# Splitting the product with the reciprocal denominators between VectorE and ScalarE in a linear-attention query stage

## What was changed

VectorE's product with the reciprocal denominators covers heads 0 to 9. For heads 10 to 15, VectorE writes the reciprocals times EPS_KERN into the row of `kst` that this batch no longer needs, and ScalarE computes `qf * rden + rden * EPS_KERN` head by head, at the end of its body, for the tile two steps back. `qn_ready` counts two events a tile; the new semaphore `qn_scaled` counts ScalarE's. TensorE waits for it before the second four transposes.

```diff
+        NORM = 10
             def offset(n, u):
...
-                wait_free(dve, qn_ready, n, depth=3)
+                wait_free(dve, qn_ready, n, per=2, depth=3)
+                wait_free(dve, qn_scaled, n, depth=3)
             def normalise(n):
...
-                wait_free(dve, qn_ready, n, depth=1)
+                wait_free(dve, qn_ready, n, per=2, depth=1)
+                wait_free(dve, qn_scaled, n, depth=1)
                 nc.vector.tensor_reduce(den[:], wsum[:], AX.X, ADD).then_inc(den_ready, 1)
                 dve.wait_ge(den_ready, n + 1)
                 nc.vector.reciprocal(den[:], den[:]).then_inc(rden_ready, 1)
                 dve.wait_ge(rden_ready, n + 1)
+                nc.vector.tensor_scalar(kst[:, n // JT, :], den[:], EPS_KERN, None, MUL).then_inc(qn_ready, 1)
                 wait_free(dve, qn_turned, n, per=2)
-                nc.vector.scalar_tensor_tensor(qn[:, n % 2, :].rearrange("p (h m) -> p h m", m=M),
-                                               qf[:, n % 3, :].rearrange("p (h m) -> p h m", m=M), EPS_KERN,
-                                               bc(den[:], 2, M), ADD, MUL).then_inc(qn_ready, 1)
+                nc.vector.scalar_tensor_tensor(qn[:, n % 2, 0:NORM * M].rearrange("p (h m) -> p h m", m=M),
+                                               qf[:, n % 3, 0:NORM * M].rearrange("p (h m) -> p h m", m=M), EPS_KERN,
+                                               bc(den[:, 0:NORM], 2, M), ADD, MUL).then_inc(qn_ready, 1)
...
+            def scale_heads(n):
+
+                act.wait_ge(qn_ready, 2 * n + 1)
+                wait_free(act, qn_turned, n, per=2)
+                for h in range(NORM, HEADS):
+                    cols = slice(h * M, (h + 1) * M)
+                    last = nc.scalar.activation(qn[:, n % 2, cols], qf[:, n % 3, cols], ACT.Identity, bias=kst[:, n // JT, h:h + 1],
+                                                scale=den[:, h:h + 1])
+                last.then_inc(qn_scaled, 1)
...
                 if inside(it, TILES):
                     exp(it, 1)
+                if inside(it - 2, TILES):
+                    scale_heads(it - 2)
...
-                    pe.wait_ge(qn_ready, n + 1)
+                    pe.wait_ge(qn_ready, 2 * n + 2)
                     for u in range(2):
+                        if u:
+                            pe.wait_ge(qn_scaled, n + 1)
                         wait_free(pe, qn_kept, 2 * n + u)
```

More of the change, by code:

```diff
@@ L878, in queries_phase @@
             t.sem(n) for n in ("gs_ready", "kv_ready", "kv_kept", "out_ready", "out_kept"))
+        qn_scaled = t.sem("qn_scaled")
         x1_stats, x1_agg, x1_variance, x1_deviation = (t.sem(n) for n in ("x1_stats", "x1_agg", "x1_variance", "x1_deviation"))
```

## The computation

```python
qf  = ratio * (exp(q @ proj - diag - max) + EPS_KERN)
kv  = einsum('bnhm,bnhd->bhmd', kf, v)
num = einsum('bnhm,bhmd->bnhd', qf, kv)
den = einsum('bnhm,bhm->bnh', qf, sum(kf, axis=1))
attn = num / den[..., None]
attn_out = einsum('bnhd,hdo->bno', attn, Wo)
```

## Baseline

| | |
|---|---|
| time, median of 3 runs | 700.87 us (699.05 to 700.89) |
| the profiled execution's own time | 701.33 us |
| its span (core 4, the slowest) | 699.1 us (cores: 692.3 to 699.1) |
| busy, share of the span | PE 87%, DVE 74%, ACT 55%, POOL 66% |
| `qry_qn` product, VectorE L952, 128x1024 | x32, 1624 ns each, first start 229.1 us, last 449.9 us |
| `qry_off` sum, VectorE L936 | x64, 422 ns each |

### Profiler output for the unedited kernel

The page is one execution under the profiler, slowest core; times in us unless marked ns, Lnnn a source line. Parts: engine busy times, 40 slices in busy tenths (PEclk is TensorE's granted clock), DMA queues, the critical chain, the costliest instruction groups (busy, mean ns, idle before and its releaser), DMA issues. The chain is left out here.

```text
span 698.8 us, 12826 instructions; the slowest of 8 cores (692.3 to 699.1 us)
## 1 busy us (share of the span) xinstructions
PE 610.7 (87%) x4103; PEld 474.8 (68%) x4103; DVE 520.0 (74%) x1489; ACT 380.9 (55%) x736; POOL 458.9 (66%) x564
## 2 busy tenths in 40 slices
PE   5999899999997899999999999759999988846667
PEld 5755565555545687888778787749899977514567
DVE  3777777777745898888898888637888762589964
ACT  3676667667653556556565556436677743123321
POOL 3366756665643889999999999712777541347770
PEclk9999999999999999999999999968999999655555
DMA  8200000000002111111111110040000000000000
GB/s 220 77 1 1 2 0 2 2 0 1 2 0 65 32 30 33 61 31 31 31 52 42 31 32 31 1 136 1 1 1 1 2 1 1 1 0 1 5 5 9
DMA packets 12438, 17.13 MB, mean 25 GB/s; under 512 B 1954, under 2 KB 9044, under 8 KB 12244
## 3 DMA queue, kind: packets, MB, share of 16 engines
q1 hardware_dynamic: 12372, 16.32, 8.2%
HBM read 15.92 MB, written 0.33 MB: 23 GB/s over the span
## 5 line engine op out<-in xcount | busy, mean ns | idle before, releaser
L1007 POOL TENSOR_TENSOR qry_weigh<-qry_qf,qry_ksb 128x512 f32<-128x512 f32 x64 | 96.6, 1510 | 0.2 <-POOL qry_wsum L1011 0.2
L1052 ACT ACTIVATE qry_qf<-qry_qf 128x512 f32<-128x512 f32 x64 | 40.2, 628 | 86.6 <-DVE qry_qf L940 86.6
L516 POOL TENSOR_TENSOR key_half<-key_sq 128x256 f32<-128x256 f32 x64 | 46.3, 729 | 33.5 <-ACT key_sq L751 32.7
L1158 PEld LDWEIGHTS qry_pO<-w_G,qry_qnT 128*128 128x128 f32 x512 | 63.5, 196 | 6.8 <-ACT qry_qnT L1076 4.3
L1158 PE MATMUL qry_pO<-w_G,qry_qnT 128*128 128x128 f32 x512 | 64.2, 280 | 3.6 <-ACT qry_qnT L1076 3.6
L1011 POOL TENSOR_TENSOR qry_wsum<-qry_weigh 128x256 f32<-128x256 f32 x64 | 60.7, 948 | 5.0
L652 PE MATMUL key_pG<-key_arg,w_h 128*128 128x512 f32 x128 | 61.7, 607 | 1.7 <-ACT key_arg L757 1.7
L999 POOL TENSOR_TENSOR qry_shift<-qry_sq 128x256 f32<-128x256 f32 x64 | 47.0, 734 | 21.4 <-ACT qry_sq L1046 11.4
L366 DVE TENSOR_REDUCE key_rmax<-key_pD 128x1 f32<-128x512 f32 x64 | 43.9, 686 | 22.5 <-PE key_pD L88 22.5
L952 DVE SCALAR_TENSOR_TENSOR qry_qn<-qry_qf,qry_den 128x1024 f32<-128x1024 f32 x32 | 52.0, 1624 | 1.1
L383 DVE TENSOR_TENSOR key_arg<-key_pD,key_diag 128x512 f32<-128x512 f32 x64 | 44.2, 691 | 2.2
(11 more groups left out here) (316 smaller groups left out, 1831.4 us busy)
## 6 DMA issues: line engine op xcount, KB each, us to landing
qry_ksb<-ks_rows SPq DMA_DIRECT2D x16, 512.0 KB, 4.5
w_wq<-in_L_ffn_w_q SPq DMA_DIRECT2D x1, 1024.0 KB, 9.9
w_x<-in_L_attn_x SPq DMA_DIRECT2D x1, 768.0 KB, 11.4
w_G<-in_L_attn_Wk SPq DMA_DIRECT2D x1, 512.0 KB, 4.4
w_G<-in_L_attn_Wq SPq DMA_DIRECT2D x1, 512.0 KB, 6.7
w_G<-in_L_attn_Wv SPq DMA_DIRECT2D x1, 512.0 KB, 10.7
w_G<-in_L_attn_Wo SPq DMA_DIRECT2D x1, 512.0 KB, 12.6
w_down<-in_L_ffn_down_embed SPq DMA_DIRECT2D x1, 512.0 KB, 8.1
```

Of the source, the lines that this page charges most:

```text
L516: nc.gpsimd.tensor_tensor(half[:, u, :, :], heads[:, :, 0:DH // 2], heads[:, :, DH // 2:DH], ADD).then_inc(sq_halved, 1)
L1007: nc.gpsimd.tensor_tensor(weigh[:, cols], qf[:, n % 3, cols], ksb[:, b % 2, cols], MUL).then_inc(weighed, 1)
L1158: last = nc.tensor.matmul(pO[:, 0, 0:D], qnT[:, p, :], kv[:, b, p, :], start=(p == 0), stop=(p == PAIRS - 1))
```

## A guess before measuring

The query stage (7.1 us a tile) was taken as bound by a ring through all engines, none simply full. Scalings of 2.1 us less 0.8 given back made +1.3 us a tile, +40 us: 741 us, 8 in 10 between 716 and 770.

## Measured

Run time went up by 8.2%.

The changed kernel takes 757.54 us (median of 4 runs, 757.02 to 758.85) where the kernel before takes 700.88 us in the same comparison: ratio 1.0816, 95% interval 1.080 to 1.0832. It is slower by 57 us. The forecast was 741 us, in a range of 716 to 770. In some executions the cores of one die are granted less clock and take some per cent longer: the ratios leave these out, the medians do not.

What follows compares the result with a forecast made beforehand.

Steps and rivals of the forecast that it cites:

- a ring through all engines: Query stage: a cycle of exp, square, halvings, weighing, offset sum and subtraction sets the tile period; 6.25 us plus hand-overs and waits.
- It enters the ring whole: Between the second exp and the next tile's first square: the scalings' full 2.1 us goes into the tile period.
- The size of the scalings, 2.1 us: Six added ScalarE operations a tile: estimated 0.43 us each at 64 columns, neighbours overlapping by some 0.1 us.
- It also holds back TensorE: TensorE's second half of transposes, next key-value product and next projection wait for the scalings; no separate size given.
- VectorE's product leaves the stretch in which GpSimd weighs, which gives back 0.8 us: Query stage: weighing takes up to 2.3 us beside VectorE's product, otherwise 1.3; 0.8 us a tile given back.
- The strongest way to the other side: Rival: 0.2 us scalings mostly in ScalarE's idle time before exps, VectorE relief 0.3 us a tile; 691 us; faster 0.05.

## Afterwards

### Why the prediction was right, and where a term missed

**Main cause.** Six ScalarE operations, 2.08 us a tile, were put between the second exp and the next tile's first square, while transposes on TensorE and the next denominators on VectorE wait for their end as well. That place is in a ring through all engines, so their length goes into every tile: 7.12 us became 9.01. Moved to the place where ScalarE idles ahead of the first exp, the same operations gave 696.1 us (ratio to the kernel before 0.990), against 757.5 us. Replaced in place by one of 0.69 us, which gives all six heads the factors of one, they gave 709.3 us. Both are shown by runs.

**The parts of the loss.** Tiles that hold no matmul at a lower clock (undisturbed tiles, in the mean of a pair) took 7.18 us in the kernel before, 6.86 with VectorE doing ten heads and nobody the other six, 7.46 with 0.69 us of scaling in the place of the change, and 8.84 with 2.08 us. So VectorE's relief gives back 0.32 us, the first 0.69 us of scaling cost 0.60, and the 1.39 us more cost 1.38. On the slowest core the average of all tiles is 9.01 us instead of 8.84, because 8 tiles that hold matmuls at the lower clock took 0.7 to 1.0 us longer each.

**"It enters the ring whole."** Right: 1.98 us of 2.08. The rival reading was that the scalings fit the time in which ScalarE idles. They do fit it: in the kernel with the scalings moved, ScalarE is busy 32.85 of 36 us and the kernel is faster than before. The share of busy time did not decide, the place in the order did.

**The size of the scalings, 2.1 us.** Right: 2.08 us for six, 427 ns each. The Trainium skill, "ScalarE: Activation LUTs", section "What ACT_TABLE_LOAD costs", gives 186 ns + 0.833 ns a column, 93 ns more for each per-partition operand and 93 ns of overlap between neighbours; an estimate from that page is 425 ns for one and 2.09 us for six. The trace agrees.

**"It also holds back TensorE."** Right, and nearly as long as the path over the square and GpSimd. With two buffers for the reciprocals, so that VectorE no longer waits for the scalings themselves, an undisturbed tile took 8.55 us; with TensorE's transposes freed as well 8.49; with the next square put ahead of the scalings instead 8.65. So opening either path alone gained nothing.

**"VectorE's product leaves the stretch in which GpSimd weighs, which gives back 0.8 us."** This step failed: the product got shorter, but it did not leave. In each of the two kernels every one of the 29 products after the first few tiles (from 236 to 440 us before, to 500 us now) overlaps a weighing or a fold of GpSimd, and that one is stretched. First the kernel before, then the changed one:

```profile
408.99 1.35 DVE L952 SCALAR_TENSOR_TENSOR qry_qn<-qry_qf,qry_den 128x1024 f32<-128x1024 f32 x1
...
409.22 2.25 POOL L1007 TENSOR_TENSOR qry_weigh<-qry_qf,qry_ksb 128x512 f32<-128x512 f32 x1
```

```profile
402.54 0.82 DVE L957 SCALAR_TENSOR_TENSOR qry_qn<-qry_qf,qry_den 128x640 f32<-128x640 f32 x1
402.55 1.95 POOL L1012 TENSOR_TENSOR qry_weigh<-qry_qf,qry_ksb 128x512 f32<-128x512 f32 x1
```

In turn it is a weighing (1.28 us when alone, 2.25 before, 1.95 now) and a fold (0.73 alone, 1.60 before, 1.27 now). In the groups' means that is 2 x (59 + 89) ns = 0.3 us a tile, and the kernel with VectorE's part alone, 692.0 us, gives 0.32 to 0.35. So the tile grew by 1.9 us and not by 1.3: nearly 0.5 us of the difference is this term.

**What the prediction didn't name.** The lower clock of some matmuls is the other 0.2 us a tile, about 7 us of the slowest core's stage; the forecast put it at nothing. And VectorE's next reduction waits for the scalings too, as the reciprocals have one buffer. With two buffers the kernel took 744.1 us instead of 757.5, so 13 us depend on it. An undisturbed tile gets 0.3 us shorter (8.55 instead of 8.84), about 9 us in all, which is part of the 1.98 and not a sum on top of it; that the rest comes from the clock is argued, not isolated.

**"The strongest way to the other side", 691 us.** It named the right condition, scalings in ScalarE's idle time ahead of its exps and 0.3 us of VectorE's relief out of the ring. That kernel exists: 696.1 us with 6.93 us a tile. It needed another place in the order, not shorter operations.

**Luck.** It had little part: the two misses both made the forecast too low, and only 0.1 us, by which the scalings were put too high, goes against them.

### What to carry to other kernels

Before giving work to an engine that is half idle, find the point of its program order at which its inputs are ready and its next operation is still waiting, and put it there. Here that point was ahead of the first exp; half a body later the same 2.08 us cost 61 us more. An operation that gets shorter still collides with another engine's as long as it starts in the same stretch, so count on the shortening and not on the end of the collision. And look at who else is made to wait by the new signal, and by a buffer that now has a second reader.

### What was unexpected on the hardware

**The smallest operation waits for GpSimd.** VectorE's 128x16 product of the reciprocals takes 174 ns at the least and up to 855:

```profile
L955 DVE TENSOR_SCALAR qry_kst<-qry_den x32: 174/377/855, 229.1 to 508.3; 128x16 f32<-128x16 f32 x32
```

It is one or the other: of the 29 between 236 and 500 us, 14 took 0.83 to 0.85 us and 15 took 0.17 or 0.18. All 14 started 0.46 or 0.47 us into a weighing of GpSimd and ended within 0.04 us of its end, as the one from 412.43 to 413.28 did (the weighing: 411.97 + 1.29 = 413.26). The 15 started just ahead of a weighing, as the one at 402.46 did (the weighing: 402.55). Right behind the former, VectorE's large product (413.20 to 414.01) stretched GpSimd's fold from 0.73 to 1.27 us. The Trainium skill, "SBUF — State Buffer", section "Who interferes with whom", says that VectorE and GpSimd share a port pair, that a `tensor_scalar` in a two-port mode holds it or is fully blocked, whoever issues first, and that an instruction of VectorE with two SBUF inputs contends with GpSimd's reads. The trace agrees: the small operation is blocked to the end of the weighing. An estimate of what this costs, from 14 times 0.67 us in 29 tiles, is 0.3 us a tile of VectorE's time.

**TensorE's clock fell in some tiles of the stage with long waits.** From 248 to 446 us the kernel before was granted 1.00 (2.4 GHz) throughout. The changed kernel's stage was granted 0.93 to 0.96 on its cores, in stretches of 1.00 and 0.91 from 248 us on, the latter a mixture of 2.4 and 1.2 GHz. At 401.36 us TensorE had waited 2.24 us for the scalings, and the projection behind them ran slow; at 383.69 us it had waited 2.25 us, and the projection ran at full speed:

```profile
383.69 0.65 PE L1162 MATMUL qry_pE<-w_ident,qry_qn 128*128 128x128 f32 x4 [2.25 <-ACT qry_qn L1065]
385.64 0.40 PE L87 MATMUL qry_pK<-w_Wq_low,w_hT_high 128*128 128x512 f32 x1
...
401.36 0.66 PE L1162 MATMUL qry_pE<-w_ident,qry_qn 128*128 128x128 f32 x4 [2.24 <-ACT qry_qn L1065]
...
403.76 0.63 PE L87 MATMUL qry_pK<-w_Wq_low,w_hT_high 128*128 128x512 f32 x1
```

The six matmuls of that half took from 385.30 to 386.97 us, 1.67 us, and from 403.17 to 406.10 us, 2.93 us; the tiles that hold them took 9.09 and 9.98 us. So the lower clock made the stage longer: on the core whose stage was granted 0.96 a tile took 8.86 us on average, on those with 0.93 8.98 to 9.01. What makes the clock fall is not isolated. In the kernel before, in the one with one short scaling (TensorE's waits for it 1.1 us at most between 260 and 430 us) and in the one with TensorE freed, no tile of the core read lost time to it after the first few; in the kernels with waits of over 2 us some tiles did, but on one core of the two-buffer kernel, with 20 waits of up to 2.3 us between 260 and 430 us, none did.
